# Source terms of 11 and 14 groups gathered, target terms in contiguous rows, two piece buffers, and four GpSimd transfers in flight

## What was changed

- In each attention layer's first `ng` pieces of 16 chunks (11 of 26 in layer 0, 14 of 26 in layer 2) the source terms come from a table in memory, TERM, of 3125 rows of H floats: GpSimd gathers 128 rows per chunk with an indirect transfer, at most four in flight. For these pieces only the target's place is loaded and made a one-hot.
- TERM is written in the stage that makes the node table, from a copy of the source terms (`asT`).
- `adx` has its chunks innermost, so that an eviction writes 416 contiguous elements; the matmul of the target terms reads it with a stride of 416.
- In preparation the broadcast rows of LROW have two buffers, the second where `x` will lie; `x` is loaded after the last of them has been used. The sort's transfers are at most four in flight, where it were eight.

```diff
--- before.py
+++ after.py
@@ -1432,7 +1432,7 @@
     pSEL = [at(p0 + 4600 + 1000 * i, 20, 2 * T) for i in range(2)]
     pST = at(p0 + 6600, NB, T, dt=BF16)
     pX = [at(p0 + 11600 + 3500 * i, PB, 2 * T + P, dt=BF16) for i in range(2)]
-    pLR = at(p0 + 18600, PB, P, dt=BF16)
+    pLR = [at(p0 + 18600, PB, P, dt=BF16), at(X0, PB, P, dt=BF16)]
     pHB = at(p0 + 21600, T, NB + 1)
     pSL = [at(p0 + 31640 + 1250 * i, 20, P, dt=BF16) for i in range(2)]
     pTR = [at(p0 + 31640 - 31640 * i, PB, P, p=T, dt=BF16) for i in range(2)]
@@ -1460,11 +1460,11 @@
                 e.wait_ge(*of("p", "address", b // PB))
                 if b == 0:
                     e.wait_ge(*of("p", "padded"))
-            if b > 7:
-                e.wait_ge(*of("p", "moved", b - 8))
+            if b > 3:
+                e.wait_ge(*of("p", "moved", b - 4))
             e.indirect_dma_start(out=REC[:, :], out_offset=bass.IndirectOffsetOnAxis(ap=ADR[:, b:b + 1], axis=0),
-                                 in_=VAL[:, b, :], in_offset=None).then_inc(*land("sort%d" % (b % 8), "p", "moved", b))
-        for i in range(8):
+                                 in_=VAL[:, b, :], in_offset=None).then_inc(*land("sort%d" % (b % 4), "p", "moved", b))
+        for i in range(4):
             e.wait_ge(*of("p", "moved", NB - 1 - i))
 
     def edges_sp(e):
@@ -1472,7 +1472,6 @@
         e.dma_start(pSI, inp["src"].rearrange("(p b) -> p b", b=NB)).then_inc(*land("edges"))
         e.dma_start(pW, inp["edge_weight"].rearrange("(p b) -> p b", b=NB)).then_inc(
             *land("edges", "p", "edges"))
-        e.dma_start(X, rows(inp["x"], P)).then_inc(*land("x", "x"))
 
     def prep_sp(e):
         e.wait_ge(*of("p", "pad"))
@@ -1484,13 +1483,14 @@
         e.wait_ge(*of("p", "rows"))
         e.wait_ge(*of("p", "count"))
         for i in range(NB // PB):
-            if i:
-                e.wait_ge(*of("p", "onehot", i - 1))
             if i > 1:
+                e.wait_ge(*of("p", "onehot", i - 2))
                 e.wait_ge(*of("p", "pairsmm", 20 * i - 21))
-            e.dma_start(pLR, LROW[i * PB:(i + 1) * PB, :].partition_broadcast(P)).then_inc(*land("prep_b"))
+            e.dma_start(pLR[i % 2], LROW[i * PB:(i + 1) * PB, :].partition_broadcast(P)).then_inc(*land("prep_b%d" % (i % 2)))
             e.dma_start(pTR[i % 2], TROW[i * PB:(i + 1) * PB, :].partition_broadcast(T)).then_inc(
-                *land("prep_b", "p", "piece", i))
+                *land("prep_b%d" % (i % 2), "p", "piece", i))
+        e.wait_ge(*of("p", "onehot", NB // PB - 1))
+        e.dma_start(X, rows(inp["x"], P)).then_inc(*land("x", "x"))
         e.wait_ge(*of("x"))
 
     def prep_pe(e):
@@ -1641,7 +1641,7 @@
                     e.wait_ge(*of("p", "piece", i))
                     if i > 1:
                         e.wait_ge(*of("p", "pairsmm", 20 * i - 21))
-                    e.tensor_scalar(x[:, :, 2 * T:], pLR, iotaP[0:P, :], None, ALU.is_equal).then_inc(
+                    e.tensor_scalar(x[:, :, 2 * T:], pLR[i % 2], iotaP[0:P, :], None, ALU.is_equal).then_inc(
                         *put("prep_v", "p", "onehot", i))
                 elif step == 1:
                     e.tensor_scalar(pTR[i % 2], pTR[i % 2], iotaP[0:T, :], None, ALU.is_equal).then_inc(*put("prep_v"))
@@ -1894,9 +1894,9 @@
 
 
     class Gat:
-        def __init__(self, g, pre, H, C, eps):
-            self.g, self.pre, self.H, self.C, self.eps = g, pre, H, C, eps
-            self.table = dd("TAB" + g, [N, H * (C + 1)])
+        def __init__(self, g, pre, H, C, eps, ng):
+            self.g, self.pre, self.H, self.C, self.eps, self.ng = g, pre, H, C, eps, ng
+            self.table, self.terms = dd("TAB" + g, [N, H * (C + 1)]), dd("TERM" + g, [N, H])
             o = S0 + 6250
             self.h1 = at(o, T, H, C + 1)
             o += 6600
@@ -1907,6 +1907,7 @@
             o += 1900
             self.W, self.att = at(o, 2, D, p=128), [at(o + 512 + 256 * i, D) for i in range(2)]
             self.bi, self.ga, self.be = (at(o + 256 * i, D) for i in range(3))
+            self.asT = at(o, T, H)
             o += 1024
             assert o <= 28600
             B = 28600
@@ -1914,7 +1915,7 @@
             self.dt = at(16000, 6 * H, P, p=T, dt=BF16)
             self.as3 = [at(8000 + 100 * j, H * T, dt=BF16) for j in range(3)]
             self.big = at(8300, H * T, p=T, dt=BF16)
-            self.adx = at(B, KC, 2 * H, 3, p=P, dt=BF16)
+            self.adx = at(B, 6 * H, KC, p=P, dt=BF16)
             self.pieces = [[at(38600 + 3072 * i + 1024 * j, 2048, p=(P, P, T)[j], dt=BF16) for j in range(3)]
                            for i in range(2)]
             self.as_ = at(8404, KC, H, p=128)
@@ -1930,7 +1931,7 @@
             self.out = at(XN0, T, D)
             self.node = [at(12900 + 200 * i, T, H) for i in range(4)]
 
-    gats = [Gat("a0", "L0_gnn", 4, 64, 1e-16), Gat("a2", "L2_gnn", 8, 32, 0.0)]
+    gats = [Gat("a0", "L0_gnn", 4, 64, 1e-16, 11), Gat("a2", "L2_gnn", 8, 32, 0.0, 14)]
 
     def source_sp(e, a):
         e.dma_start(a.W, mat(inp[a.pre + "_W"])).then_inc(*land("gat_w"))
@@ -1942,7 +1943,9 @@
             e.wait_ge(*of(a.g, "out", t0 + 3))
             e.dma_start(rows(a.table, P)[:, t0:t0 + 5, :], a.h1[:, t0:t0 + 5].rearrange("p t h c -> p t (h c)")).then_inc(
                 *land("gat_t", a.g, "table"))
-        e.wait_ge(*of(a.g, "table"))
+        e.wait_ge(*of(a.g, "term"))
+        e.dma_start(rows(a.terms, P), a.asT).then_inc(*land("gat_t", a.g, "terms"))
+        e.wait_ge(*of(a.g, "terms"))
 
     def source_pe(e, a):
         e.wait_ge(*of(a.g, "loads"))
@@ -1973,6 +1976,8 @@
                                 ALU.mult).then_inc(*put("gat_v"))
             e.wait_ge(*last("gat_v"))
             settle(e, e.tensor_reduce(dst.rearrange("p h t -> p t h"), tmp, AX, ALU.add), "gat_v")
+            if dst is a.asN:
+                e.tensor_copy(a.asT, dst.rearrange("p h t -> p t h")).then_inc(*put("gat_v", a.g, "term"))
         settle(e, e.tensor_tensor(a.slN, a.asN, a.adN, ALU.add), "gat_v")
         settle(e, e.scalar_tensor_tensor(out=a.slN, in0=a.slN, scalar=0.2, in1=a.slN, op0=ALU.mult, op1=ALU.max), "gat_v")
 
@@ -1980,11 +1985,23 @@
 
 
 
+
+    def logits_pool(e, a):
+        e.wait_ge(*of(a.g, "terms"))
+        for k in range(16 * a.ng):
+            if k > 3:
+                e.wait_ge(*of(a.g, "term", k - 4))
+            e.indirect_dma_start(out=a.as_[:, k, :], out_offset=None, in_=a.terms[:, :],
+                                 in_offset=bass.IndirectOffsetOnAxis(ap=eidx[:, k:k + 1], axis=0)).then_inc(
+                *land("logit_g%d" % (k % 4), a.g, "term", k))
+
     def logits_sp(e, a):
         for i in range(KC // 16):
+            if i > 1:
+                e.wait_ge(*of(a.g, "looked", i - 2))
             for j, src in enumerate((SLR, DLR, STR)):
-                if i > 1:
-                    e.wait_ge(*of(a.g, "looked", i - 2))
+                if i < a.ng and j != 1:
+                    continue
                 e.dma_start(a.pieces[i % 2][j], src.rearrange("r j -> (r j)")[i * 2048:(i + 1) * 2048].partition_broadcast(
                     (P, P, T)[j])).then_inc(*land("logit_p%d" % (i % 2), a.g, "piece", i))
 
@@ -2016,7 +2033,7 @@
         for i in range(KC // 16):
             sl, dl, st = a.pieces[i % 2]
             e.wait_ge(*of(a.g, "hots", i))
-            for c in range(16 // per):
+            for c in range(16 // per if i >= a.ng else 0):
                 ps, before = banks.take(a.g, "as", i, c)
                 if before:
                     e.wait_ge(*of(*before))
@@ -2035,7 +2052,7 @@
                 for j in range(per2):
                     k = c * per2 + j
                     ins = e.matmul(ps[:, j * 6 * H:(j + 1) * 6 * H], dl[:, k * 128:(k + 1) * 128],
-                                   a.adx[:, i * 16 + k].rearrange("p j s -> p (j s)"), start=True, stop=True)
+                                   a.adx[:, :, i * 16 + k], start=True, stop=True)
                 ins.then_inc(*put("logit_p", a.g, "dsmm", i, c))
             book.steps[a.g, "looked", i] = book.steps[a.g, "dsmm", i, H // 4 - 1]
 
@@ -2044,7 +2061,7 @@
         for n in range(6 * H):
             if n % 2:
                 e.wait_ge(*of(a.g, "adxmm", n))
-                e.activation(a.adx[:, :, n // 3, n % 3], banks.of(a.g, "adx", n)[0:P, 0:KC], ACT.Copy).then_inc(
+                e.activation(a.adx[:, n, :], banks.of(a.g, "adx", n)[0:P, 0:KC], ACT.Copy).then_inc(
                     *put("logit_s", a.g, "adx", n))
 
     def logits_dve(e, a):
@@ -2066,7 +2083,7 @@
         for n in range(6 * H):
             if n % 2 == 0:
                 e.wait_ge(*of(a.g, "adxmm", n))
-                e.tensor_copy(a.adx[:, :, n // 3, n % 3], banks.of(a.g, "adx", n)[0:P, 0:KC]).then_inc(
+                e.tensor_copy(a.adx[:, n, :], banks.of(a.g, "adx", n)[0:P, 0:KC]).then_inc(
                     *put("logit_v", a.g, "adx", n))
         per = 512 // HT - (1 if H == 4 else 0)
 
```

(4 more changed lines are left out.)

## The computation

```python
def _L0_gnn_ref(x, edge_index, W, att_src, att_dst, bias, gamma, beta):   # N=3125, E=50000, H=4, C=64
    loops = jnp.arange(n, dtype=edge_index.dtype)
    src = jnp.concatenate([edge_index[0], loops])
    dst = jnp.concatenate([edge_index[1], loops])
    h = (x @ W).reshape(n, H, C)
    a_src = jnp.einsum('nhc,hc->nh', h, att_src)
    a_dst = jnp.einsum('nhc,hc->nh', h, att_dst)
    alpha = a_src[src] + a_dst[dst]
    alpha = jnp.where(alpha >= 0, alpha, NEG_SLOPE * alpha)
    seg_max = jax.ops.segment_max(alpha, dst, num_segments=n)
    alpha = jnp.exp(alpha - seg_max[dst])
    seg_sum = jax.ops.segment_sum(alpha, dst, num_segments=n)
    alpha = alpha / (seg_sum[dst] + 1e-16)
    msg = h[src] * alpha[:, :, None]
    out = jax.ops.segment_sum(msg, dst, num_segments=n)
    ...
```

## Baseline

| | value |
|---|---|
| median of 3 runs | 9578.48 us |
| profiled execution | 9572.92 us |
| its span | 9571.2 us |
| mean granted TensorE clock | 0.725 |
| TensorE matmul busy | 6527.7 us (68%) |
| VectorE busy | 4658.4 us (49%) |
| GpSimd busy | 3730.6 us (39%) |
| ScalarE busy | 1024.1 us (11%) |

### Profiler output for the unedited kernel

One profiled execution on the slowest core, in us unless ns is written; L12 is line 12 of the kernel. 1 busy time (PEld: TensorE's weight loads), 2 busy tenths in 40 slices (PEclk: granted clock), 3 DMA queues, 4 the chain that ended last, 5 costly groups with the idle time before them and its releaser, 6 DMA issues. The chain is left out here.

```text
span 9571.2 us, 74385 instructions
## 1 busy us (share of the span) xinstructions
PE 6527.7 (68%) x22206; PEld 3665.4 (38%) x22206; DVE 4658.4 (49%) x11112; ACT 1024.1 (11%) x2395; POOL 3730.6 (39%) x3733
## 2 busy tenths in 40 slices
PE   4434586773867767757677957666677877776686
PEld 3223343333633333335543432245333322433575
DVE  6326546666234444453236476677343377345311
ACT  1111201111210010011121011111000000000121
POOL 2563003661516636624200046500465366465132
PEclk9998755656975565569885566678665999655798
DMA  1000122332613323326301123300233366233354
GB/s 48 21 23 9 35 96 68 93 89 75 179 52 93 91 59 93 92 48 165 95 13 60 67 59 94 85 16 6 87 92 73 121 183 179 77 91 75 128 162 134
DMA packets 335705, 796.30 MB, mean 83 GB/s; under 512 B 79773, under 2 KB 189364, under 8 KB 321146
## 3 DMA queue, kind: packets, MB, share of 16 engines
q0 software_dynamic: 202752, 490.56, 19.9%
q1 hardware_dynamic: 132563, 300.99, 9.3%
HBM read 714.20 MB, written 77.09 MB: 83 GB/s over the span
## 5 line engine op out<-in xcount | busy, mean ns | idle before, releaser
L1843 PE MATMUL bank<-arena 128*125 128x256 f32 (+3 forms) x5824 | 3137.5, 649 | 1206.3 <-DMA arena<-TAB,arena 268.3
L1828 POOL DMA_INDIRECT arena<-TAB,arena x2080 | 1969.0, 947 | 1963.9 <-DMA TAB<-arena 953.8
L1843 PEld LDWEIGHTS bank<-arena 128*125 128x125 f32 x5824 | 1292.6, 274 | 3049.8 <-issue 921.3
L1881 DVE TENSOR_TENSOR arena<-bank,arena 125x256 f32 (+3 forms) x2912 | 1359.1, 467 | 1901.4 <-PE bank L1843 1118.5
L1828 POOL DMA_INDIRECT arena<-TABa,arena x832 | 806.8, 970 | 2020.9 <-SPq L138 1612.1
L1861 DVE TENSOR_SCALAR arena<-arena 128x125 f32<-128x125 f32 x2080 | 650.2, 313 | 51.0 <-DMA TAB<-arena 51.0
L1107 PE MATMUL bank<-arena 128*128 128x256 f32 x2048 | 492.3, 397 | 139.1 <-DVE arena L1265 76.3
L1465 POOL DMA_INDIRECT REC<-arena x400 | 420.0, 1050 | 419.3 <-DVE arena L1683 299.2
L1056 POOL DMA_INDIRECT SUM<-arena x192 | 307.7, 1603 | 636.6 <-DVE arena L1277 601.5
L297 PE MATMUL bank<-arena 128*125 128x256 f32 (+2 forms) x1600 | 428.2, 425 | 162.3 <-issue 40.1
L1274 DVE TENSOR_TENSOR arena<-bank,arena 128x512 f32<-128x512 f32 x96 | 66.4, 692 | 928.6 <-PE bank L1121 928.6
(11 more groups left out here) (459 smaller groups left out, 6040.7 us busy)
## 6 DMA issues: line engine op xcount, KB each, us to landing
arena<-L_ffn_pack SPq DMA_DIRECT2D x32, 2054.0 KB
arena<-L_ffn_pack SPq DMA_DIRECT2D x64, 1026.0 KB
arena<-TAB,arena POOLq DMA_INDIRECT x2080
arena<-SLR SPq DMA_DIRECT2D x52, 500.0 KB
arena<-DLR SPq DMA_DIRECT2D x52, 500.0 KB
arena<-TABa,arena POOLq DMA_INDIRECT x832
TAB<-arena SPq DMA_DIRECT2D x20, 625.0 KB
arena<-L_ffn_b SPq DMA_DIRECT2D x96, 128.0 KB
```

Of the source, the lines that this page charges most:

```text
L1828: e.indirect_dma_start(out=m.G[k % RING][:, 0:m.width], out_offset=None, in_=m.table[:, :], in_offset=bass.IndirectOffsetOnAxis(ap=eidx[:, ...
L1843: e.matmul(ps[0:P, 0:m.full], m.S[k % SRING], m.G[k % RING], start=True, stop=True).then_inc(*put("pass_p", m.g, "summed", k))
L1881: e.tensor_tensor(o, banks.of(m.g, "added", k)[0:P, 0:m.full], o, ALU.add).then_inc(*put("pass_v", m.g, "added", k))
```

## A guess before measuring

GpSimd's transfers were to set both logits stages' ends; saving 74 and 139 us there and 20 in the sort, less 10 for writing terms, gave 223 us: 9355 us predicted, 8 times in 10 between 9270 and 9460.

## On the chip

Change in run time: +1.5%.

The kernel after takes 9724.82 us (median of 6 runs, 9709.70 to 9729.84) against 9577.62 us before on the same chips: the ratio is 1.015, with a 95% interval of 1.0137 to 1.0163. It is slower, by 147 us.

The account below looks back on a forecast made before the run.

Parts of the forecast that it names:

- TensorE bounds the loops before: Logits loops before the change: TensorE sets the pace, piece reload close behind; about 10.9 and an estimated 14.5 us a piece.
- The shortened path of TensorE takes 232 and 282 us: Two logits stages: start, short pieces and full pieces sum to 18 + 50 + 164 and 45 + 63 + 174 us.
- GpSimd issues its 176 and 224 transfers in 238 and 302 us: Gathers of the two logits stages: 1.35 us each, the price taken from the sort's 400 transfers.
- So the stage is the longer of the two, 243 and 307 us: Logits stages end with GpSimd's transfers plus about 5 us landing: 243 against 317, 307 against 446; 74 and 139 us saved.
- Four in flight might be too few, with landings of 8 us, and the kernel end near 9615 us: Logits gathers, strongest way to a slower kernel: one per 2 us, stages 357 and 453 us; slower given 0.03.
- The second buffer saves some 20 us in the sort, and four transfers instead of eight cost nothing there: Sort: second buffer hides some 20 of VectorE's 28.3 us wait for pieces; four transfers in flight fall beside VectorE's work.
- Writing the terms costs 5 us a layer: Attention layers: writing the terms out and waiting for them adds an estimated 5 us a layer, 10 us in the sum.

## Afterwards

### Why the prediction was wrong

The main cause: while GpSimd issues indirect transfers back to back, TensorE completes a matmul only each 2.80 us, so the gathers do not run beside TensorE's part of the stage but nearly in series with it. The two logits stages grew from 320.5 and 453.7 us to 443.1 and 555.6; with the same kernel less its gathers (those source terms left at zero) they take 239.7 and 292.4 us and the kernel 9206.21 us (0.9648 of before). With 176 gathers put beside full pieces, with no work taken away, layer 0's stage grew to 512.8 us, and each group of 16 matmuls took 44.80 us.

- *TensorE bounds the loops before.* This was right for layer 2, whose source matmuls waited 9.0 us in all for one-hots. In layer 0 they waited 43.9 us of the loop's 287, and the one-hots 159.0 us for loads, so there the loads set part of the pace.
- *The shortened path of TensorE takes 232 and 282 us.* This was right to 2 and 1%, but only without gathers: 235.9 and 285.1 us up to the same point, the last three whole-array operations. A short piece (one without source matmuls) took 4.2 us on average where 4.5 were estimated, and the contiguous copies take 0.52 us for 2.47. The 1% in layer 2 has luck in it: by the prediction's own figures (446 us less 26 pieces of 14.5, less 30 saved) the start of that stage is 39 us and not the 45 that were added, and the sum 276.
- *GpSimd issues its 176 and 224 transfers in 238 and 302 us.* This was right and a little high: 226.7 us (1094.4 to 1321.1) and about 288 us, 1.29 us a gather on average.
- *So the stage is the longer of the two, 243 and 307 us.* This is the step that failed: 443.1 and 555.6 us were measured. The maximum of two paths supposes that the engines leave each other alone, and so put the price of their overlap at nothing. In layer 0 TensorE started eight short pieces by 1309 us, the later ones about 45 us apart. The eighth was reduced at 1340.4, 19 us after the last gather; the other three came 3.9 us apart, and then all 15 full ones, 170 us. So the stage is about the 226.7 us of issuing and 216 us behind it, 443.1 together.
- *Four in flight might be too few, with landings of 8 us, and the kernel end near 9615 us.* The way to a slower kernel that was named is not the one that came. GpSimd waited 8.7 us in all for landings of its 400 gathers. With one in flight, landings did become the limit (560 us for 176), and then TensorE was free: all pieces were done 237 us after the start of the stage, and the kernel took 9927.99 us.
- *The second buffer saves some 20 us in the sort, and four transfers instead of eight cost nothing there.* The size was wrong and so was its source: the stretch to the logits fell by 75.1 us, and with eight transfers allowed again the logits start at 1164.1 us instead of 1094.2. In the sort VectorE reads what TensorE has made in 200 pair operations; their waits put down to "remote" (a releaser for which the profile has no instruction) were 260.6 us before, 144.4 with four in flight, and 312.8 with eight and the second buffer. I read this as the same hold: GpSimd waits 20 times for a landing (20.5 us) and TensorE gets on in these pauses. The trace after agrees: the pauses all fall before 471 us, where 9 to 14 pair operations are done in 20 us, and from 515 to 649 us, without a pause, they come 16.8 us apart. That the pauses let TensorE through is still argued; no run changed them alone. The last address comes 126.8 us earlier and the logits only 75.1. Most of the rest went into the norm that follows: GpSimd still issued transfers beside it until 750.9 us, and from its first statistics to the matmuls after it (L297) it took 88.1 us, where it had taken 46.8.
- *Writing the terms costs 5 us a layer.* No cost shows: the stretch from the end of the logits in layer 0 to their start in layer 2 holds one such write and went from 3557.5 to 3554.5 us.

The sign was there before the change. In the sort of the kernel before, VectorE waited 260.6 us for "remote" on matmuls that had started long before, 16 us at a time, in the stretches where GpSimd issued transfers. I took the rows of the sort only for the price of a transfer, and not for what its neighbours did beside it. Two of these operations that waited, in the kernel before (start, length, and in brackets the wait):

```profile
257.62 0.42 DVE L1663 SCALAR_TENSOR_TENSOR arena<-bank,arena 125x250 bf16<-125x250 f32 x1 [15.68 <-remote]
274.42 0.42 DVE L1663 SCALAR_TENSOR_TENSOR arena<-bank,arena 125x250 bf16<-125x250 f32 x1 [16.38 <-remote]
```

They are 16.80 us apart with six matmuls to each (1200 matmuls for 200 operations), and that is 2.80 us a matmul again. The granted clock was 1.00 here, the level of 2.4 GHz, and about 0.5 in the logits, so the 2.80 us do not go by TensorE's clock.

Nor is TensorE the only engine that is held. In the norm of the kernel after, while GpSimd issues the last transfers of the sort and no matmul runs (650 to 735 us), VectorE's statistics go as follows:

```profile
711.67 0.58 DVE L228 BATCH_NORM_AGGREGATE arena<-arena 125x2 f32<-125x6 f32 x7 [9.41 <-remote]
713.03 0.18 DVE L228 BATCH_NORM_AGGREGATE arena<-arena 125x2 f32<-125x6 f32 x1 [0.78 <-issue]
714.43 0.18 DVE L228 BATCH_NORM_AGGREGATE arena<-arena 125x2 f32<-125x6 f32 x1 [1.22 <-issue]
```

In the kernel before, GpSimd had begun its last transfers only at 794.8 us; the first of these steps ran without such waits, which set in from 824 us on:

```profile
812.01 4.34 DVE L224 BATCH_NORM_STATS2 arena<-arena 125x6 f32<-125x256 f32 x13 [0.15 <-DVEq L2578]
816.39 0.98 DVE L228 BATCH_NORM_AGGREGATE arena<-arena 125x2 f32<-125x6 f32 x13
```

So VectorE, too, gets an instruction done mostly each 1.40 us after the first few, and waited 9.41 us though all before it was its own work; the instructions themselves took no longer than elsewhere. SyncE's issues of loads in this stretch came mostly 1.40 us apart too (0.4 to 0.5 in the kernel before). A matmul comes with a weight load, so two instructions of 1.40 us would be the 2.80; that is a reading of these rows, and no run tests it.

What stays open is where in the chip the instructions wait. The trace shows a late semaphore update; it does not tell a late end of the matmul from a late update, and that VectorE is held beside no matmul speaks for a place that the engines share. Nor do the runs tell whether the recording of instructions itself has a part in it. It is not the landing of small transfers: as many plain ones of ScalarE, at 1.23 us each, left the kernel at 9213.54 us. Nor is it a fixed cost of each gather, since one in flight held nothing. Memsets of GpSimd in place of the gathers made another conflict, with VectorE, and so could not tell whether any dense work of GpSimd would do. The Trainium skill's page "SBUF — State Buffer", section "Who interferes with whom", says that TensorE waits on no one at SBUF; whoever takes from it that a stream of gathers is free for TensorE is contradicted by the 2.80 us a matmul, whatever the place of the wait is.

### What to carry to other kernels

Before work is moved to GpSimd's indirect transfers beside TensorE, look in the profile for a stretch where both already run, and read the waits of whoever consumes the matmuls: waits of "remote" or "issue" there, long after the matmuls started, mean that the two do not overlap. Count such work as added to TensorE's time and not as the longer of two, unless GpSimd pauses, and look at the small instructions of VectorE beside it as well. Where the rows could be had by plain transfers of ScalarE, as many of them did not have this cost. A cap on transfers in flight can let TensorE through if it makes GpSimd pause: in the sort, four instead of eight brought the next stage forward by 70 us; in the logits, with four in flight, GpSimd waited only 8.7 us in all for landings, and TensorE was held.

### What was not expected of the hardware

- Beside back-to-back indirect transfers of GpSimd a matmul completes each 2.80 us, with 24 columns as with 100: 44.80 us for 16 in both cases, and 16.80 us for six in the sort at twice the granted clock. The hold comes late: in layer 0, 22 us after the stream began, the reduction of the first short piece had waited only 4.25 us, the next ones 8.67, 29.82, and then 38.4 to 38.6, as if a queue had to fill first. That reading is not tested.
- The same stream slows VectorE where no matmul runs: in the norm one statistics instruction came mostly each 1.40 us, where 13 in a row had taken 4.34 us before (0.33 each).
- Back-to-back memsets of GpSimd held one running pass of VectorE for 117.8 us, until the last memset, though each memset took 0.39 to 1.03 us.
- With one gather in flight a landing takes 2.4 us in the median, and up to 6.8 us beside loads of 500 KB; after the last load it took at most 3.2 us.
